# A four-layer transformer kernel: sparse product masked in the expert phase, GpSimd's sums held behind VectorE's, projections begun one attention step sooner

## The chip, the cores and the metric

The kernel runs on one core of a Trainium2 chip, as one program. The metric is the time of one execution on the device in microseconds (us). A core has TensorE (PE, whose weight loads are listed as PEld), VectorE (DVE), ScalarE (ACT), GpSimd (POOL) and SyncE (SP), which issues most DMAs. Each engine takes its instructions in order and waits on semaphores.

## The reference

x is 4 blocks of 512 tokens with 512 features, float32. Four layers follow each other, each as x + layernorm(f(layernorm(x))):

```python
x = x + ln(attention(ln(x)))     # 32 heads, 8 key/value heads, rotary, causal
x = x + ln(moe(ln(x)))           # 16 experts of 128, top 2, and a shared one of 512
x = x + ln(sparse(ln(x)))        # gelu(x @ ((w1.T @ w2.T) * mask) + b2)
x = x + ln(ffn(ln(x)))           # silu(gate) * up, 1376 wide, low-rank terms added
```

## The kernel before

Products that need more precision than one pass are split into a high and a low half of each operand and done as three matmuls (`split_product`, L81 to L83). The program has four phases with a barrier between them.

**Front phase (attention).** Tokens come in 16 tiles of 128, heads in 32 steps (4 chunks of tokens times 8 groups of heads). Six tiles are projected ahead of the steps (`OPENING`); the other ten are projected beside them. `SIDE_AT` lists the steps in which such a tile begins: its norm is turned and its queries are projected in step n (`first_half(n)`), its keys, values and rotation follow in step n + 1 (`second_half(n)`). In the second half ACT copies the highest of three bf16 parts into the buffer `parts` (`part_high`, L314 and L316). The buffer holds one chunk; from tile 4 on the copy first waits, on `qk_out` of the chunk before, until all 15 stores of that chunk have landed in DRAM. `store_parts(c)` issues these from SP's queue, in the steps that `STORE_AT` = (4, 12, 20) names, behind two other things of the step: `load(n + 3)`, and `maxima(n + 1)` (L214), which moves ACT's turned maxima (`max_copy(n + 1)`, L339) into the stack that TensorE reads in the next step. `load(n)` (L207, L209) waits for `qk_out` of its own chunk.

In a step n ACT does eleven exponentials (`exps(n, 0)` to `exps(n, 10)`, L328) of scores that TensorE leaves in two banks (`scoresT`, L633). Between them stand, by hand, `max_copy(n + 1)` behind the sixth, `v_copy` behind that, and `part_high` behind the ninth. TensorE's `scoresT(n + 1, 0)` waits until `exps(n, 9)` is done. On DVE `remainder` (L446) needs `part_high`, and the last two `maxima` (L455) of the step stand behind it.

**Output phase.** The output product, two layernorms, and the router.

**Expert phase.** The 4096 token slots are sorted into `TILES` = 47 tiles of one expert each. A tile is gathered (L1069, POOL), turned, multiplied (L1229), gated, multiplied again (L1243), and copied to `y` (L1192, DVE, `result`), which has two buffers; SP stores them (L1049), and `result(i)` waits for the store of tile i - 2. DVE does `product(i)` (L1186), then `result(i - 1)`; TensorE's `turn_act(i)` waits for `product(i)`, and `gate_up(i + 1)` stands behind it. Behind the second turned tile SP issues the loads of `xc` (2 x 1 MB) and `w12` (1 MB, the unmasked product w1.T @ w2.T, made in the front phase). Ahead of the tiles, ACT and DVE split the first shared unit's weights into `first_halves`. In SBUF these lie where `mask` lies.

**Back phase.** 60 units (`UNIT_STEPS`) of gate, up and down products, of the shared expert and then of the last layer. In unit k DVE makes the low half of the gate and up weights of unit k + 1 (L1645, two inputs in SBUF), the low half of the down weights (L1649), and the product of gate and up (L1762); TensorE's gate product of unit k + 1 waits for the first of them. Beside the units run the chunks' layernorms and sums at fixed distances from `MIX_AT` = (5, 12, 26, 37). In unit 12 two chunks meet: VectorE does `pair_sums` of chunk 1 (L1714, four before the gated product and four behind its low half), and GpSimd does x + row of chunk 0 (L1513, four sums of 128x512). At its start SP issues seven loads, waits for `up_done` of unit 0, loads the mask over `first_halves`, and goes on to `xc` of chunk 1 and to the units' weights. Behind unit 1 DVE multiplies `w12` by the mask into `w_masked`; ACT and DVE split that behind units 2 and 3.

Of the kernel before, what the change touches and what calls it, by code (L numbers as in the profile page):

```python
# [21 lines left out]
P = 128  # L22
D = 512
# [26 lines left out]
SIDE_AT = (0, 1, 4, 6, 8, 10, 12, 14, 16, 18)  # L50
# [947 lines left out]
def expert_phase(nc, s, m, dram):  # L998
# [5 lines left out]
    with ExitStack() as ctx:  # L1004
# [34 lines left out]
        @block.sync  # L1039
        def _(sp):  # L1040
            for lo, hi in ((0, LATE // 2), (LATE // 2, LATE)):
                sp.dma_start(m.experts[:, lo:hi], dram.experts[:, lo:hi]).then_inc(s.experts_in, 16)
            sp.wait_ge(s.slot_turned, 2)
            for h in range(2):
                sp.dma_start(m.xc[:, 0, h].rearrange("p k n -> p (k n)").bitcast(F32), dram.xnT[h, :, 0]).then_inc(s.xc_in[0], 16)
            sp.dma_start(m.w12, dram.w12.rearrange("p (k n) -> p k n", k=KD)).then_inc(s.product_in, 16)
            for i in range(TILES):
                sp.wait_ge(s.slot_y, i + 1)
                sp.dma_start(dram.slot_y[i * P:(i + 1) * P, :], y[i % 2][:]).then_inc(s.y_out[i % 2], 16)  # L1049
# [23 lines left out]
        def _(a):  # L1073
# [28 lines left out]
            for i in range(TILES):  # L1102
                gate(i)
                if i + 1 < TILES:
                    turned(i + 1)
                act_turned(i)

        @block.vector
        def _(v):
# [69 lines left out]
            v.wait_ge(s.split_gh, 1)  # L1179
            nc.vector.tensor_tensor(m.first_halves[:, 1], m.first_g, m.first_halves[:, 0], ALU.subtract).then_inc(s.split_gl, 1)  # L1180
# [145 lines left out]
def back_phase(nc, s, m, dram):  # L1326
# [6 lines left out]
    with ExitStack() as ctx:  # L1333
# [28 lines left out]
        masked, a_raw = high("w_masked", [P, KD, D]), high("lora_a_raw", [LORA_ROWS, 3, D])  # L1362
# [22 lines left out]
        def _(sp):  # L1385
# [59 lines left out]
            sp.wait_ge(s.up_done, 1)  # L1445
            sp.dma_start(m.mask, dram.mask.rearrange("(k p) n -> p k n", p=P)).then_inc(s.mask_in, 16)
# [36 lines left out]
        def _(pool):  # L1483
# [14 lines left out]
            for k in range(UNIT_STEPS):  # L1498
# [25 lines left out]
        def _(a):  # L1524
# [96 lines left out]
            for k in range(UNIT_STEPS):  # L1621
# [20 lines left out]
        def _(v):  # L1642
# [134 lines left out]
            for k in range(UNIT_STEPS):  # L1777
                step(k)
                if k == 1:
                    v.wait_ge(s.product_in, 16)  # L1780
                    v.wait_ge(s.mask_in, 16)
                    for j in range(KD):
                        nc.vector.tensor_tensor(masked[:, j, :], m.w12[:, j, :], m.mask[:, j, :], ALU.mult).then_inc(s.w_masked, 1)
# [4 lines left out]
                if k == 3:  # L1788
                    for j in range(KD):
                        v.wait_ge(s.w_high, j + 1)  # L1790
                        nc.vector.tensor_tensor(al[:, j, :], masked[:, j, :], ah[:, j, :], ALU.subtract).then_inc(s.w_low, 1)
# [130 lines left out]
class Semaphores:  # L1922
# [27 lines left out]
    def last_phases(self, sem):  # L1950
# [8 lines left out]
        self.split_gh, self.split_gl = (sem(n) for n in "split_gh split_gl".split())  # L1959
        self.product_in, self.mask_in = (sem(n) for n in "product_in mask_in".split())  # L1960

    def back_phases(self, sem):
# [6 lines left out]
        self.w_masked, self.w_high, self.w_low, self.b2_in = (sem(n) for n in "w_masked w_high w_low b2_in".split())  # L1969
# [126 lines left out]
```

## Time and profile before

| what | value |
|---|---|
| time, median of 3 runs (lowest to highest) | 1347.0 us (1346.88 to 1349.91) |
| time of the profiled execution | 1340.62 us |
| its span in the trace | 1338.9 us |
| mean granted TensorE clock | 0.968 |
| PE busy | 1233.7 us (92%), 7019 matmuls |
| DVE, ACT, POOL busy | 759.9 us (57%), 588.0 us (44%), 302.8 us (23%) |
| DMA | 202.59 MB, mean 151 GB/s |

The page cuts the span into 40 slices. Attention lies from about 70 to 457 us, the output phase to about 555, the expert phase to about 750, the back phase to the end. TensorE is the busy engine in all of them but at the phases' edges. The granted clock is given as a share of full speed: 1.00 is 2.4 GHz, 0.50 is 1.2 GHz.

### The profile page before, as it was taken

What the parts mean: (1) busy time and instruction counts of PE and PEld (TensorE: products, weight loads), DVE (VectorE), ACT (ScalarE), POOL (GpSimd) and SP (SyncE); (2) the same over time, 40 slices, a digit from 0 to 9 for tenths busy, and PEclk for the clock granted to TensorE, in tenths of its full rate; (3) what the DMA queues carried; (4) which work ended last, traced back from release to release, by engine and by line L of the source; (5) the groups of instructions that cost most, each with busy time, mean ns of one, the idle gap of its engine ahead of it and who ended that gap; (6) DMA issues with size and microseconds to landing.
All of it is one profiled execution on the core that took longest, in us unless ns stands there. A gap on an engine that the chain in (4) does not pass through costs nothing. (4 is left out here: it accounts for less than half of the span.)

```text
span 1338.9 us, 19892 instructions
## 1 busy us (share of the span) xinstructions
PE 1233.7 (92%) x7019; PEld 886.8 (66%) x7019; DVE 759.9 (57%) x1570; ACT 588.0 (44%) x1111; POOL 302.8 (23%) x328
## 2 busy tenths in 40 slices
PE   5889999999899789479999999989999999999997
PEld 4545555555345467356666678868888888888886
DVE  5577777777687288632222367496675525523313
ACT  2145655655566544223333246474543343442212
POOL 3313323323222133132222113150300320300100
PEclk9989999999899799679999999989999999999999
DMA  6251311411444224554444675235676565544562
GB/s 237 71 138 32 117 46 31 117 46 40 126 135 124 71 95 189 239 196 146 154 143 154 214 263 189 79 107 210 200 277 233 184 208 186 189 167 171 199 230 98
DMA packets 102512, 202.59 MB, mean 151 GB/s; under 512 B 12112, under 2 KB 52592, under 8 KB 99856
## 3 DMA queue, kind: packets, MB, share of 16 engines
q1 hardware_dynamic: 96096, 180.60, 39.4%
q0 software_dynamic: 6320, 20.71, 5.3%
q8 instruction: 59, 0.97, 0.3%
q14 instruction: 37, 0.30, 0.1%
HBM read 144.13 MB, written 56.89 MB: 150 GB/s over the span
## 5 line engine op out<-in xcount | busy, mean ns | idle before, releaser
L455 DVE TENSOR_REDUCE row_max<-ps_banks 128x1 f32<-128x512 f32 (+3 forms) x352 | 214.6, 638 | 72.9 <-PE ps_banks L615 70.9
L328 ACT ACTIVATE weightsT<-ps_banks 128x512 f32<-128x512 f32 (+1 forms) x352 | 183.0, 563 | 122.9 <-PE ps_banks L633 121.4
L614 PE MATMUL ps_banks<-k_stack,q_stack 96*128 96x256 bf16 (+3 forms) x512 | 140.2, 308 | 5.1 <-DMA k_stack<-k_stack 3.7
L633 PE MATMUL ps_banks<-q_stack,k_stack 98*128 98x256 bf16 (+3 forms) x512 | 130.0, 306 | 12.3 <-DMA q_stack<-maxT 7.6
L257 POOL TENSOR_SCALAR_AFFINE_SELECT weightsT<-weightsT 128x512 f32<-128x512 f32 x128 | 79.9, 636 | 235.5 <-ACT weightsT L328 235.5
L1762 DVE TENSOR_TENSOR act<-silu,ps_up 128x512 f32<-128x512 f32 x60 | 41.2, 686 | 152.2 <-PE ps_up L83 109.1
L1229 PE MATMUL slot_ps_g<-experts,slot_xT 128*128 x376 | 95.3, 397 | 7.7 <-issue 1.7
L615 PE MATMUL ps_banks<-causal,ident 128*128 128x128 bf16 x512 | 101.1, 223 | 0.0
L1601 ACT ACTIVATE silu<-ps_gate 128x512 f32<-128x512 f32 x60 | 35.9, 599 | 147.5 <-PE ps_gate L83 147.5
L81 PE MATMUL ps_gate<-xc,gate_up_h 128*128 128x512 f32 x236 | 94.7, 401 | 6.0 <-DVE gate_up_l L1645 6.0
L643 PE MATMUL ps_banks<-weightsT,v_pad 128*32 128x512 f32 (+3 forms) x1024 | 97.4, 453 | 1.1 <-POOL weightsT L257 1.1
L81 PE MATMUL ps_down<-down_h,act_h 128*128 128x512 f32 x240 | 95.8, 399 | 0.0
L1229 PEld LDWEIGHTS slot_ps_g<-experts,slot_xT 128*128 128x128 f32 x376 | 68.7, 193 | 40.8 <-issue 33.1
L633 PEld LDWEIGHTS ps_banks<-q_stack,k_stack 98*128 98x128 bf16 x512 | 42.4, 98 | 79.3 <-ACT weightsT L328 30.2
L83 PE MATMUL ps_gate<-xc,gate_up_l 128*128 128x512 f32 x236 | 93.7, 397 | 0.0
L83 PE MATMUL ps_down<-down_h,act_l 128*128 128x512 f32 x240 | 93.7, 390 | 0.0
L82 PE MATMUL ps_gate<-xc,gate_up_h 128*128 128x512 f32 x236 | 93.5, 396 | 0.0
L82 PE MATMUL ps_down<-down_l,act_h 128*128 128x512 f32 x240 | 93.4, 389 | 0.0
L81 PE MATMUL ps_up<-xc,gate_up_h 128*128 128x512 f32 x236 | 93.1, 394 | 0.0
L83 PE MATMUL ps_up<-xc,gate_up_l 128*128 128x512 f32 x236 | 92.0, 390 | 0.0
L82 PE MATMUL ps_up<-xc,gate_up_h 128*128 128x512 f32 x236 | 91.9, 389 | 0.0
L1608 ACT CAST act_h<-act 128x512 fp32r<-128x512 f32 x60 | 37.3, 621 | 101.1 <-DVE act L1762 100.8
(264 smaller groups left out, 2524.1 us busy)
## 6 DMA issues: line engine op xcount, KB each, us to landing
gate_up_h<-folded_g SPq DMA_DIRECT2D x33, 512.0 KB, 3.4
gate_up_l<-folded_g SPq DMA_DIRECT2D x33, 512.0 KB, 4.5
slot_y<-slot_y SPq DMA_DIRECT2D x47, 256.0 KB, 2.9
down_h<-folded_d SPq DMA_DIRECT2D x33, 256.0 KB, 2.7
down_l<-folded_d SPq DMA_DIRECT2D x33, 256.0 KB, 3.1
xc<-xnT SPq DMA_DIRECT2D x8, 1024.0 KB, 7.9
experts<-in_experts SPq DMA_DIRECT2D x10, 756.0 KB, 4.5
q_parts<-qkT_parts SPq DMA_DIRECT2D x48, 128.0 KB
```

Source lines behind the costliest of these rows:

```text
L81: nc.tensor.matmul(out, wh, xh, start=first, stop=False)
L82: nc.tensor.matmul(out, wh, xl, start=False, stop=False)
L83: return nc.tensor.matmul(out, wl, xh, start=False, stop=last)
L257: nc.gpsimd.affine_select(out=weights(n, j)[:, :, 0:P], in_=weights(n, j)[:, :, 0:P], compare_op=ALU.is_ge, fill=0.0, base=0, pattern=[[0, ...
L328: nc.scalar.activation(weights(n, j)[:, hs[0]:hs[-1] + 1, 0:w], scoreT_bank(n, r)[:, 0:len(hs) * w].rearrange("p (h n) -> p h n", n=w), AC ...
L455: nc.vector.tensor_reduce(row_max[n % 2][:, at:at + (len(hs) - 1) * TPB + 1:TPB], score_bank(n, k)[:, 0:len(hs) * w].rearrange("p (h n) -> ...
L614: nc.tensor.matmul(out[:, o * w:(o + 1) * w], qs[n % BUF][0:KS, h, i * P:(i + 1) * P], ks[n % BUF][0:KS, 0:w], start=True, stop=False)
L615: last = nc.tensor.matmul(out[:, o * w + i * P:(o + 1) * w], m.ident16[:], m.causal[:], start=False, stop=True)
L633: last = nc.tensor.matmul(scoreT_bank(n, r)[:, o * w:(o + 1) * w], ks[n % BUF][0:KM, j * P:(j + 1) * P], qs[n % BUF][0:KM, h, j * P:T], st ...
L643: last = nc.tensor.matmul(ps_o[h * HB:(h + 1) * HB, j * P:T], m.v_pad[:, n // HKV * TPB + j, n % HKV, :], weights(n, j)[:, h, 0:T - j * P] ...
L1229: last = nc.tensor.matmul(ps_g[:, i % 2, 0:2 * INTER], xT[i % 2][:, k, :], m.experts[:, bass.ds(w + k * 2 * INTER, 2 * INTER)], start=k == ...
L1762: nc.vector.tensor_tensor(act[:], silu[:], ps_u[:], ALU.mult).then_inc(s.product, 1)
```

## The change

It does three things. `SIDE_AT` becomes (0, 1, 3, 5, 7, 9, 11, 13, 15, 17): tiles 8 to 15 are projected one step earlier; `STORE_AT` stays. The mask is loaded in the expert phase, right behind `w12` and ahead of the stores of `y`; DVE masks `w12` in place at tiles 19 to 22, one quarter each, and the first unit's halves, which need the mask's place, are made at tile 25 (ACT) and tile 27 (DVE). And in unit 12 of the back phase GpSimd waits until all eight pair sums of chunk 1 are done before it begins its four.

```diff
-SIDE_AT = (0, 1, 4, 6, 8, 10, 12, 14, 16, 18)
+SIDE_AT = (0, 1, 3, 5, 7, 9, 11, 13, 15, 17)
...
             sp.dma_start(m.w12, dram.w12.rearrange("p (k n) -> p k n", k=KD)).then_inc(s.product_in, 16)
+            sp.dma_start(m.mask, dram.mask.rearrange("(k p) n -> p k n", p=P)).then_inc(s.mask_in, 16)
...
-            a.wait_ge(s.weight_at, 1)
-            a.wait_ge(s.g_in[0], 16)
-            nc.scalar.copy(m.first_halves[:, 0], m.first_g).then_inc(s.split_gh, 1)
+            def first_unit_high():
+                a.wait_ge(s.w_masked, KD)
+                a.wait_ge(s.g_in[0], 16)
+                nc.scalar.copy(m.first_halves[:, 0], m.first_g).then_inc(s.split_gh, 1)
...
+                if i == TILES // 2 + 2:
+                    first_unit_high()
                 gate(i)
...
+            def masked_product(j):
+                v.wait_ge(s.product_in, 16)
+                v.wait_ge(s.mask_in, 16)
+                nc.vector.tensor_tensor(m.w12[:, j, :], m.w12[:, j, :], m.mask[:, j, :], ALU.mult).then_inc(s.w_masked, 1)
...
+                if 0 <= i - TILES // 2 + KD < KD:
+                    masked_product(i - TILES // 2 + KD)
+                if i == TILES // 2 + 4:
+                    first_unit_low()
                 product(i)
...
-            sp.wait_ge(s.up_done, 1)
-            sp.dma_start(m.mask, dram.mask.rearrange("(k p) n -> p k n", p=P)).then_inc(s.mask_in, 16)
             load_xc(1)
...
                 c = mixing(k, 7)
+                if c is not None and mixing(k, 0) is not None:
+                    pool.wait_ge(s.paired, (2 * mixing(k, 0) + 2) * TPB)
...
-                    for j in range(KD):
-                        nc.vector.tensor_tensor(masked[:, j, :], m.w12[:, j, :], m.mask[:, j, :], ALU.mult).then_inc(s.w_masked, 1)
```

The order in which the instructions stand shows where they went. The first place is ACT in attention step 4, from the copy of the turned maxima (L339) on. Before, no part is copied in that step:

```order
L339 COPY maxT<-ps_banks 32x128 [waits max_in3,maxT_turned]
L304 CAST qkv_xh<-ps_banks 128x512 [waits kv_done,a1_tr]
L328 ACTIVATE weightsT<-ps_banks 128x384 [waits weighted,scoresT] x2
L328 ACTIVATE weightsT<-ps_banks 128x2x256 [waits weighted,scoresT] x2
L328 ACTIVATE weightsT<-ps_banks 128x4x128 [waits weighted,scoresT]
```

After, in the same step:

```order
L339 COPY maxT<-ps_banks 32x128 [waits max_in3,maxT_turned]
L308 COPY v_pad<-ps_banks 128x8x16 [waits rope_k]
L328 ACTIVATE weightsT<-ps_banks 128x384 [waits weighted,scoresT] x2
L328 ACTIVATE weightsT<-ps_banks 128x2x256 [waits weighted,scoresT]
L314 CAST qkT_parts<-ps_banks 128x4x128 [waits q_turned,qk_out1]
L316 CAST qkT_parts<-ps_banks 128x128 [waits k_turned]
L328 ACTIVATE weightsT<-ps_banks 128x2x256 [waits weighted,scoresT]
```

Tile 8's `part_high` (L314, L316), which waits for chunk 1's stores (`qk_out1`), moved from step 5 into step 4, the step in which SP issues these stores. Tile 12's moves from step 13 into step 12 in the same way, with `qk_out2`; SP's order in the attention is unchanged.

The second place is SP's queue from the start of the expert tiles to the start of the back phase. Before:

```order
L1045 DMA xc<-xnT 128x2048
L1046 DMA acc<-w 128x2048
L1049 DMA slot_y<-slot_y 128x512 [waits slot_y] x47
L1004 UNCONDITIONAL_BRANCH
L1384 UNCONDITIONAL_BRANCH [waits barrier_Pool_Activation_PE_DVE_SP_release]
L1389 DMA raw_g<-in_moe_gate_up 128x4x256 [waits y_out1,y_out0]
L1393 DMA raw_d<-in_moe_down 128x512
L1389 DMA wo_raw<-in_moe_gate_up 128x4x256 [waits split_gl]
L1441 DMA lora_a_raw<-in_lora_shared 96x1536
L1442 DMA b<-in_b 128x512
```

After:

```order
L1045 DMA xc<-xnT 128x2048
L1046 DMA acc<-w 128x2048
L1047 DMA acc<-in_mask 128x4x512
L1050 DMA slot_y<-slot_y 128x512 [waits slot_y] x47
L1004 UNCONDITIONAL_BRANCH
L1400 UNCONDITIONAL_BRANCH [waits barrier_Pool_Activation_PE_DVE_SP_release]
L1405 DMA raw_g<-in_moe_gate_up 128x4x256 [waits y_out1,y_out0]
```

The load of the mask (1 MB, L1047) now stands ahead of the 47 stores of `y`.

The third place is the same queue a little further on, behind the low-rank loads (L1425, L1441). Before:

```order
L1425 DMA lora_b_raw_12434<-in_lora_unit 96x384
L1446 DMA acc<-in_mask 128x4x512 [waits up_done]
L1429 DMA xc<-xnT 128x2048 x2
L1389 DMA raw_g<-in_moe_gate_up 128x4x256 [waits split_gl]
L1393 DMA wo_raw<-in_moe_down 128x512 [waits split_dl]
```

After:

```order
L1441 DMA lora_b_raw_12447<-in_lora_unit 96x384
L1445 DMA xc<-xnT 128x2048 x2
L1405 DMA raw_g<-in_moe_gate_up 128x4x256 [waits split_gl]
L1409 DMA wo_raw<-in_moe_down 128x512 [waits split_dl]
L1405 DMA wo_raw<-in_moe_gate_up 128x4x256 [waits split_gl]
```

The mask and the wait for `up_done` are gone from ahead of `xc` and of the fourth unit's weights (`raw_g`).

## Rows read from the trace of the kernel before

**Rows 1.** windows view, attention loop: busy us and (x instructions) of each engine, PEclk, DMA, GB/s

```profile
120.00:160.00 40.00, 38.58 (x341) 21.86 (x339) 31.08 (x65) 23.98 (x52) 13.60 (x18) 1.00 0.33 98
```

**Rows 2.** timeline of SP's queue around the first store of parts: start us, us, engine, line

```profile
139.13 1.16 SPq L214 DMA_DIRECT2D q_stack<-maxT  x2
...
151.01 0.64 SPq L196 DMA_DIRECT2D k_stack<-qkT_parts  x1
155.07 1.95 SPq L207 DMA_DIRECT2D q_stack<-q_parts  x3
```

**Rows 3.** the same view at the second store

```profile
238.62 1.15 SPq L214 DMA_DIRECT2D q_stack<-maxT  x2
...
253.76 1.29 SPq L207 DMA_DIRECT2D q_stack<-q_parts  x3
```

**Rows 4.** timeline of ACT one step later, with [idle before <-releaser]

```profile
151.34 0.25 ACT L339 COPY maxT<-ps_banks 32x128 bf16<-32x128 bf16 x1
...
156.81 0.58 ACT L314 CAST qkT_parts<-ps_banks 128x512 bf16<-128x512 f32 x1 [0.68 <-PE ps_banks L598]
```

**Rows 5.** timeline of PE at the step that follows

```profile
160.62 0.39 PE L633 MATMUL ps_banks<-q_stack,k_stack 98*128 98x512 bf16 x1 [1.41 <-DMA q_stack<-maxT]
```

**Rows 6.** list of waits, PE, from 80 to 460 us: total, times, longest

```profile
PE ps_banks L633 <- DMA q_stack<-maxT: 7.6, 3, 5.7
```

**Rows 7.** timeline of PE after the third store, and one step on

```profile
357.20 0.61 PE L633 MATMUL ps_banks<-q_stack,k_stack 98*128 98x512 bf16 x1 [5.67 <-DMA q_stack<-maxT]
...
363.00 0.23 PE L621 MATMUL ps_banks<-ident,max_hl 128*32 128x128 bf16 x1
...
368.58 0.38 PE L633 MATMUL ps_banks<-q_stack,k_stack 98*128 98x512 bf16 x1
...
372.34 0.23 PE L621 MATMUL ps_banks<-ident,max_hl 128*32 128x128 bf16 x1
```

**Rows 8.** windows view just after that wait

```profile
358.00:360.00 2.00, 2.00 (x13) 0.61 (x11) 1.59 (x4) 1.04 (x2) 0.00 (x0) 0.50 0.48 129
```

**Rows 9.** timeline of SP's queue at the start of the expert tiles

```profile
589.00 18.20 SPq L1049 DMA_DIRECT2D slot_y<-slot_y  x6
```

**Rows 10.** timeline of DVE there

```profile
596.70 0.69 DVE L1192 COPY slot_y<-slot_ps_y 128x512 f32<-128x512 f32 x1 [2.07 <-DMA slot_y<-slot_y]
597.86 0.29 DVE L1186 TENSOR_TENSOR slot_act<-slot_silu,slot_ps_g 128x128 f32<-128x128 f32 x1 [0.47 <-ACT slot_silu L1093]
```

**Rows 11.** windows view there

```profile
592.00:596.00 4.00, 3.87 (x17) 2.80 (x18) 0.79 (x2) 1.31 (x4) 1.06 (x2) 1.00 1.00 348
```

**Rows 12.** list of waits of the whole trace

```profile
DVE slot_act L1186 <- ACT slot_silu L1093: 91.2, 47, 6.0
```

**Rows 13.** timeline of ACT at the fourth unit of the back phase

```profile
774.50 1.05 ACT L1535 CAST gate_up_h<-raw_g 128x1024 fp32r<-128x1024 f32 x1 [7.56 <-DMA raw_g<-in_moe_gate_up]
```

**Rows 14.** timeline of PE there

```profile
776.86 0.50 PE L81 MATMUL ps_gate<-xc,gate_up_h 128*128 128x512 f32 x1 [1.87 <-DVE gate_up_l L1645]
```

**Rows 15.** windows view there

```profile
776.00:780.00 4.00, 3.14 (x10) 2.47 (x11) 3.29 (x5) 2.52 (x6) 0.00 (x0) 0.75 0.58 177
780.00:784.00 4.00, 4.00 (x16) 3.24 (x15) 2.99 (x3) 2.70 (x5) 2.02 (x2) 0.82 0.38 117
```

**Rows 16.** timeline of DVE in units 12 to 14 of the back phase

```profile
870.68 2.74 DVE L1714 SCALAR_TENSOR_TENSOR acc<-pairs,pair_weight,acc 128x512 f32<-128x512 f32 x4
...
875.31 5.86 DVE L1714 SCALAR_TENSOR_TENSOR acc<-mix_xl,pair_weight,acc 128x512 f32<-128x512 f32 x4
...
883.75 1.19 DVE L1645 TENSOR_TENSOR gate_up_l<-wo_raw,gate_up_h 128x1024 fp32r<-128x1024 f32 x1
...
890.80 2.02 DVE L1645 TENSOR_TENSOR gate_up_l<-raw_g,gate_up_h 128x1024 fp32r<-128x1024 f32 x1
```

**Rows 17.** timeline of PE there

```profile
884.99 0.79 PE L81 MATMUL ps_gate<-xc,gate_up_h 128*128 128x512 f32 x1 [3.64 <-DVE gate_up_l L1645]
...
896.44 0.66 PE L1844 MATMUL ps_spare<-ident,acc 128*128 128x128 f32 x4 [0.85 <-DVE acc L1704]
```

More of the change, by code:

```diff
@@ L1177, in _, with first_unit_low @@
             nc.vector.tensor_tensor(m.pair_weight[:, 1, :], wgt[:, 0, :], m.pair_weight[:, 0, :], ALU.mult).then_inc(s.top_weight, 1)
-            v.wait_ge(s.split_gh, 1)
-            nc.vector.tensor_tensor(m.first_halves[:, 1], m.first_g, m.first_halves[:, 0], ALU.subtract).then_inc(s.split_gl, 1)
+            def masked_product(j):
+                v.wait_ge(s.product_in, 16)
+                v.wait_ge(s.mask_in, 16)
+                nc.vector.tensor_tensor(m.w12[:, j, :], m.w12[:, j, :], m.mask[:, j, :], ALU.mult).then_inc(s.w_masked, 1)
+            def first_unit_low():
+                v.wait_ge(s.split_gh, 1)
+                nc.vector.tensor_tensor(m.first_halves[:, 1], m.first_g, m.first_halves[:, 0], ALU.subtract).then_inc(s.split_gl, 1)
             def product(i):
@@ L1361, in back_phase @@
         top[0] = shared
-        masked, a_raw = high("w_masked", [P, KD, D]), high("lora_a_raw", [LORA_ROWS, 3, D])
+        top[0] += P * TPB * KD * 4
+        a_raw = high("lora_a_raw", [LORA_ROWS, 3, D])
         ps_g, ps_u = ps("ps_gate", [P, T]), ps("ps_up", [P, T])
@@ L1627, in _ @@
                     for j in range(KD):
-                        a.wait_ge(s.w_masked, j + 1)
-                        nc.scalar.copy(ah[:, j, :], masked[:, j, :]).then_inc(s.w_high, 1)
+                        nc.scalar.copy(ah[:, j, :], m.w12[:, j, :]).then_inc(s.w_high, 1)
             nc.scalar.preload_act_table(ACT.Sqrt)
@@ L1778, in _ @@
                 step(k)
-                if k == 1:
-                    v.wait_ge(s.product_in, 16)
-                    v.wait_ge(s.mask_in, 16)
-                    for j in range(KD):
-                        nc.vector.tensor_tensor(masked[:, j, :], m.w12[:, j, :], m.mask[:, j, :], ALU.mult).then_inc(s.w_masked, 1)
                 if k == 2:
@@ L1790, in _ @@
                         v.wait_ge(s.w_high, j + 1)
-                        nc.vector.tensor_tensor(al[:, j, :], masked[:, j, :], ah[:, j, :], ALU.subtract).then_inc(s.w_low, 1)
+                        nc.vector.tensor_tensor(al[:, j, :], m.w12[:, j, :], ah[:, j, :], ALU.subtract).then_inc(s.w_low, 1)
                     v.wait_ge(s.b2_in, 16)
@@ L1958, in last_phases @@
         self.slot_aT, self.slot_actT, self.slot_down, self.slot_y = (sem(n) for n in "slot_aT slot_actT slot_down slot_y".split())
-        self.split_gh, self.split_gl = (sem(n) for n in "split_gh split_gl".split())
+        self.split_gh, self.split_gl, self.w_masked = (sem(n) for n in "split_gh split_gl w_masked".split())
         self.product_in, self.mask_in = (sem(n) for n in "product_in mask_in".split())
@@ L1968, in back_phases @@
         self.lora_in, self.lora_ah, self.lora_al, self.paired = (sem(n) for n in "lora_in lora_ah lora_al paired".split())
-        self.w_masked, self.w_high, self.w_low, self.b2_in = (sem(n) for n in "w_masked w_high w_low b2_in".split())
+        self.w_high, self.w_low, self.b2_in = (sem(n) for n in "w_high w_low b2_in".split())
         self.n_stats, self.n_moments, self.n_dev, self.n_rstd, self.n_shift = (sem(n) for n in "n_stats n_moments n_dev n_rstd n_shift".split())
```

## The prediction, made before the changed kernel ran

> **What bounds the kernel now.** I read the page first: TensorE is busy for 92% of the span, so a change counts by what it does to TensorE's idle time and clock. Then the windows view of the attention loop: 38.58 of 40 us busy at full clock, DVE 31.08 [rows 1]. So in the attention any new wait of TensorE goes into the time one to one, and moving work from one step to its neighbour brings nothing by itself. Then the timelines at the three places that the change touches: the store of a chunk's parts in attention, the start of the expert tiles, and the start and unit 12 of the back phase. In each the reader should look at two things: what ended the wait, and what stands behind the waiting instruction.
>
> **Projections one step sooner.** The ten projections cost TensorE, DVE, ACT and POOL the same as before, only one step earlier; that part is worth nothing either way. What moves is a wait. Tile 8's `part_high` on ACT may not overwrite the buffer until chunk 1's 15 stores have landed. SP issues them in step 4, behind the DMA of the maxima (L214). In the trace of before L214 begins at 139.13, the last store is issued at 151.01 and takes 0.64, and the load behind it that waits for the landing goes out at 155.07: the stores are down 15.9 us after L214 [rows 2]. At the second store it is 253.76 - 238.62 = 15.1 us [rows 3]. ACT does not wait for them before, since its `part_high` is one step later. How soon does ACT come to it? L214 starts as ACT's copy of the maxima (L339) ends. In step 5 that copy ends at 151.34 + 0.25 = 151.59, and `part_high` begins at 156.81, 5.2 us later [rows 4]. After the change both are in step 4: ACT comes 5.2 us after the copy, the stores land 15.1 to 15.9 us after it. **ACT stands 9.9 to 10.7 us**, in step 4 and again in step 12.
>
> Behind the waiting copy on ACT is `exps(n, 9)`, and TensorE may not start the next step without it. DVE's `remainder` and its last two maxima wait too, but they are due later than the exponential. TensorE ended step 5 at 160.62 - 1.41 = 159.21 [rows 5], 7.6 us after the copy of the maxima. After the change it can go on when the stores have landed and ACT has done two casts (0.58 and about 0.3) and one exponential of about 0.6, say 1.4 us: 16.5 to 17.3 us after the copy. **TensorE idles 8.9 to 9.7 us each time.**
>
> It then runs slowly for a while. The nearest row is the third store, where TensorE waits 5.67 us today, because the maxima of the next step stand in SP's queue behind a load that waits for the stores. From 357.20 it needs 5.80 us to the turn of the maxima (363.00), and one step on, without a wait, 372.34 - 368.58 = 3.76 us for the same work [rows 7]. The granted clock there is 0.50, the level of 1.2 GHz [rows 8]. So a wait of this kind costs 2.0 us on top; I take that for each of the two (bounds 1 and 2.6).
>
> Something goes as well: at steps 6 and 14 TensorE waits today for the same reason as at the third store, 1.41 us [rows 5] and 7.6 - 5.67 - 1.41 = about 0.5 us [rows 6]. After the change ACT makes the next maxima only after the stores are down, so these two waits vanish. The third store lies in step 20, which had no projection before nor has one now; its 5.67 us stay. Sum for the attention: 2 x 9.3 + 2 x 2.0 - 1.9 = **+20.7 us** (bounds 17.9 and 22.7).
>
> **The mask at the start of the expert tiles.** The first store of `y` is issued at 589.00 [rows 9], behind 3 MB of loads, and DVE's `result(2)` waits for its landing until 596.70 [rows 10]. Now 1 MB (1.05 million bytes) more stands ahead of it. The DMAs moved 348 GB/s there with a share of 1.00 [rows 11]: 3.0 us more, from 2.4 to 3.6. `result(2)` would start at about 599.7, `product(4)` right behind it at 600.4, and in the trace of before that one began at 597.86 [rows 10]. TensorE's `turn_act(4)` and the next gate product wait for it: **2.5 us** of idle, of which nothing is caught up, since the tiles are paced by TensorE. A wait of 1.87 us was enough to bring the clock down elsewhere [rows 14, 15], one of 1.41 was not [rows 5], so I add 1.5 us for the slow clock: **+4.0** (bounds 0, if the stores slip past the mask, and 6).
>
> The trace shows the store seen late behind the loads [rows 9, 10]. The Trainium skill (DMA: Bandwidth & Descriptors, section Queues, rings and completion order) says that each DMA engine takes its descriptors in ring order, but that completion is not first in, first out for one issuing engine, so that a later transfer may be done before an earlier one. By the first half the mask costs the 4.0 above, by the second at most that; the row speaks for the first.
>
> In each tile DVE waits 91.2 / 47 = 1.9 us for ACT's gate [rows 12], and ACT stands still for about as long ahead of it. The masked products (128x512, half the size of the 1.19 us subtraction in [rows 16], so about 0.6 each) and the first unit's halves (1.2 us on DVE by the same row, 1.05 on ACT by [rows 13]) go into these gaps. They are covered, and cost their own length only if a gap is already used up. Ahead of the tiles their absence gains nothing, because TensorE waits there for the gathered rows.
>
> **The start of the back phase.** ACT waits 7.56 us for the fourth unit's weights, until 774.50 [rows 13]; they are queued behind the mask. TensorE waits 1.87 us for what follows from it [rows 14], and its clock is 0.75 and 0.82 in the next two stretches of 4 us [rows 15]: 4 x 0.25 + 4 x 0.18 = 1.7 us. Without the mask the weights are there about 3 us sooner, more than the 1.87 us, so wait and slow clock both go: **-3.6 us** (bounds -1.9 and -4). What is late next there is TensorE itself. DVE's four masked products behind unit 1 stood in idle time; taking them away gains nothing.
>
> **GpSimd held in unit 12.** The second four pair sums take 5.86 us beside GpSimd's sums, the first four alone 2.74 [rows 16]: 3.1 us to be had, and TensorE waits 3.64 us behind them [rows 17]. But GpSimd's sums do not go away. They now run beside `gate_up_l` and `down_l`. Beside such sums `gate_up_l` takes 2.02 instead of 1.19 [rows 16]; `down_l` also has two inputs in SBUF, and I take about 1 us more for it. So 1.9 us are given back and 1.2 us left. TensorE starts unit 14 some 2 us sooner, but a little later it waits for DVE's normalised rows (0.85 us at 896.44 [rows 17]), and DVE is only about 1 us earlier there. TensorE then waits longer in the one place and may lose clock there. I take **-0.8 us** (bounds -2 and +2).
>
> Beside GpSimd's sums a DVE instruction with two SBUF inputs is slowed [rows 16]. The Trainium skill (SBUF — State Buffer, section Who interferes with whom) states that such an instruction and a GpSimd one that reads SBUF exclude each other for a whole instruction; moved sums then block whatever two-input work follows. By that rule each of the two could wait for up to a whole sum, and the saving would be near nothing instead of 1.2 us.
>
> **Sum.** 20.7 + 4.0 - 3.6 - 0.8 = +20.3 us. The profiled execution took 1340.6 us (span 1338.9), so it would take 1360.9; on the median of the runs, 1347.0, that is **1367 us**. The bounds add to +14 and +27, which hardly happen together.
>
> **The rivals.**
> 1. *Half the price.* TensorE's wait is as long, but the clock comes back at once, the stores of `y` slip past the mask, and the attention gives 17.9: 17.9 + 0 - 3.6 - 0.8 = +13.5, 1360 us. For it: TensorE kept its clock after 1.41 us [rows 5]. Against it: [rows 7, 8], for a wait nearer in length. Chance 0.12.
> 2. *Worse.* Each store lands later because the stopped step shifts other DMAs onto it, or the slow clock spreads into DVE's chain: +29 or more, above 1376. Nothing in the trace speaks for it. Chance 0.06.
> 3. *Faster: the stores are down in time.* If the landing came within 7.6 - 1.4 = 6.2 us of the maxima's copy, TensorE would not wait in steps 4 and 12; its two waits of 1.9 us in all would go too, and the rest gives 4.0 - 3.6 - 0.8: -2.3 us; with the mask's loads hidden it is -6.3, 1341 us. It decides at 6.2 us against a measured 15.1 to 15.9, of which SP's issue alone is 11 [rows 2]. Chance 0.03.
> 4. *The move does nothing.* ACT's wait is absorbed, or the back phase gives more: within 0.3%, that is within 4 us of 1347. Chance 0.03.
>
> **How the numbers follow.** The forecast, 1361 to 1376 around 1367, has 0.76. With rival 1 the range goes from 1359 to 1376, which should hold the time 8 times in 10. About 0.3% is what a measurement of this kernel can tell from no change: faster by more than that 0.03, within 0.03, slower by more 0.94.
>
> **What would show it.** In the profile after: ACT's L314 with two waits of about 10 us ended by the DMA of the parts, in steps 4 and 12; TensorE's L633 with about 9 us of idle each, behind ACT, and a granted clock of 0.50 after them; no wait for the maxima at steps 6 and 14. DVE's copy of `y` waiting some 5 us in the third tile. In the back phase no wait of ACT of 7 us for the fourth unit. In unit 12 pair sums of 2.7 us and a shorter wait of TensorE than 3.64. The prediction is wrong if L314 does not wait there, or if TensorE, which I hold for the bound, goes on working through ACT's wait.

## The result, and the profile after

The changed kernel took **1364.4 us**, the median of 4 runs (1362.8 to 1365.1), beside 1346.9 for the kernel before (4 runs, 1346.3 to 1349.9): a ratio of 1.0123, 95% interval 1.0106 to 1.0141, so 17.4 us slower. A second comparison (`after_again`, below) gave 1.0140 (1.0116 to 1.0163). The prediction was 1367, in a range of 1359 to 1376.

The phases can be measured in the trace from marks on TensorE: the third turn of the maxima (L621), which lies early in the attention, ahead of the first step that the change touches; the first turned row tile of the experts; and the first gate product of the back phase. The timeline of PE in the kernel before, at the second and third mark:

```profile
577.75 1.12 PE L1221 MATMUL slot_ps_x<-ident,slot_rows 128*128 128x128 f32 x4 [4.76 <-DMA slot_rows<-xn_rows,slot_token]
...
750.46 0.54 PE L81 MATMUL ps_gate<-xc,first_halves 128*128 128x512 f32 x1 [1.75 <-PEq L1004]
```

The same view of the changed kernel:

```profile
600.79 1.12 PE L1236 MATMUL slot_ps_x<-ident,slot_rows 128*128 128x128 f32 x4 [4.79 <-DMA slot_rows<-xn_rows,slot_token]
...
779.56 0.47 PE L81 MATMUL ps_gate<-xc,first_halves 128*128 128x512 f32 x1 [1.75 <-PEq L1004]
```

| stretch | before | after | difference | forecast |
|---|---|---|---|---|
| start to the third turn of the maxima | 101.4 | 103.0 | +1.6 | 0 |
| rest of the attention, and output phase | 476.4 | 497.8 | +21.4 | +20.7 |
| expert phase | 172.7 | 178.8 | +6.1 | +4.0 |
| back phase | 588.4 | 583.7 | -4.7 | -4.4 |
| span | 1338.9 | 1363.3 | +24.4 | +20.3 |

The traces lie 24.4 us apart and the medians 17.4. The profiled execution of before (1340.6) was quicker than all its other runs then, while that of after (1365.1) lies at its median. A second pair of profiles, `before_again` and `after_again`, differs by 0.1, 20.6, 5.7 and -5.2 us in the four stretches, 21.3 in all. So the 1.6 of the first stretch, which the change doesn't touch, is variation. From the first mark to the last product of the attention (L643) the two pairs give 354.5 to 375.9 us and 355.6 to 376.3, +21.4 and +20.7: the whole difference of the second row lies in the attention.

**Attention.** The timeline of ACT after, at steps 4 and 12 (it answers to [rows 4]):

```profile
159.22 0.59 ACT L314 CAST qkT_parts<-ps_banks 128x512 bf16<-128x512 f32 x1 [10.81 <-DMA k_stack<-qkT_parts]
...
269.20 0.59 ACT L314 CAST qkT_parts<-ps_banks 128x512 bf16<-128x512 f32 x1 [10.84 <-DMA k_stack<-qkT_parts]
```

SP's queue up to the first of them (to [rows 2]):

```profile
143.88 1.16 SPq L214 DMA_DIRECT2D q_stack<-maxT  x2
...
155.24 0.64 SPq L196 DMA_DIRECT2D k_stack<-qkT_parts  x1
159.21 1.29 SPq L207 DMA_DIRECT2D q_stack<-q_parts  x3
```

The list of waits of PE from 80 to 480 us (to [rows 6]):

```profile
PE ps_banks L633 <- ACT weightsT L328: 21.1, 6, 9.2
PE ps_banks L633 <- DMA q_stack<-maxT: 5.9, 1, 5.9
```

And the windows view of the ten us that follow (PE busy is the first number behind the length, PEclk the third from the end):

```profile
160.00:162.00 2.00, 1.38 (x5) 0.65 (x6) 2.00 (x5) 1.56 (x3) 1.23 (x2) 0.50 0.73 194
162.00:164.00 2.00, 2.00 (x12) 0.44 (x11) 1.83 (x5) 1.21 (x2) 0.00 (x0) 0.50 0.20 56
164.00:166.00 2.00, 2.00 (x13) 0.64 (x12) 0.69 (x1) 1.33 (x3) 0.09 (x1) 0.50 0.00 0
166.00:168.00 2.00, 2.00 (x13) 1.25 (x12) 1.16 (x2) 1.50 (x5) 1.91 (x2) 0.82 0.00 0
168.00:170.00 2.00, 2.00 (x18) 0.74 (x17) 1.41 (x3) 1.33 (x3) 0.60 (x1) 1.00 0.02 4
```

The reader should see one chain: the stores are down 159.21 - 143.88 = 15.3 us after the maxima's DMA, ACT's cast starts in the same instant, and TensorE has waited some 9 us for the exponential behind it. Of the three waits for the maxima one is left. Then TensorE runs at 0.50, the level of 1.2 GHz, for five to six us.

**Start of the expert tiles.** Timeline of DVE (to [rows 10]), of PE, and the list of DMAs (its last number is the us from issue to landing):

```profile
624.88 0.69 DVE L1203 COPY slot_y<-slot_ps_y 128x512 f32<-128x512 f32 x1 [7.17 <-DMA slot_y<-slot_y]
```

```profile
625.82 0.47 PE L1252 MATMUL slot_ps_a<-ident,slot_act 128*128 128x128 f32 x1 [3.92 <-DVE slot_act L1197]
626.66 3.78 PE L1244 MATMUL slot_ps_g<-experts,slot_xT 128*128 x8 [0.37 <-issue]
```

```profile
acc<-w SPq DMA_DIRECT2D x1, 1024.0 KB, 10.3
acc<-in_mask SPq DMA_DIRECT2D x1, 1024.0 KB, 15.0
```

VectorE waits 7.17 us where it waited 2.07; TensorE idles 3.92 us, and does the next gate product in 3.78 us instead of 1.99.

**Back phase.** ACT's wait for the fourth unit is shorter (timeline of ACT, to [rows 13]), and TensorE doesn't wait there:

```profile
800.71 1.05 ACT L1551 CAST gate_up_h<-raw_g 128x1024 fp32r<-128x1024 f32 x1 [5.17 <-DMA raw_g<-in_moe_gate_up]
```

In unit 12 the timelines of DVE (to [rows 16]), POOL, and PE (to [rows 17]):

```profile
900.11 2.73 DVE L1729 SCALAR_TENSOR_TENSOR acc<-mix_xl,pair_weight,acc 128x512 f32<-128x512 f32 x4
...
905.42 1.19 DVE L1660 TENSOR_TENSOR gate_up_l<-wo_raw,gate_up_h 128x1024 fp32r<-128x1024 f32 x1
906.53 1.78 DVE L1664 TENSOR_TENSOR down_l<-raw_d,down_h 128x512 fp32r<-128x512 f32 x1
...
914.15 2.03 DVE L1660 TENSOR_TENSOR gate_up_l<-raw_g,gate_up_h 128x1024 fp32r<-128x1024 f32 x1
```

```profile
902.92 6.54 POOL L1529 TENSOR_TENSOR x<-x,acc 128x512 f32<-128x512 f32 x4 [14.81 <-DVE acc L1729]
```

```profile
906.67 0.50 PE L81 MATMUL ps_gate<-xc,gate_up_h 128*128 128x512 f32 x1 [0.51 <-DVE gate_up_l L1660]
...
919.76 1.12 PE L1854 MATMUL ps_spare<-ident,acc 128*128 128x128 f32 x4 [5.11 <-DVE acc L1719]
```

The pair sums fell from 5.86 to 2.73 us and TensorE's wait from 3.64 to 0.51. But its wait for the normalised rows grew from 0.85 to 5.11, and the 0.50 clock now stands behind that one.

### The profile page after: what moved, and what is told of

It reads as the page before. It is cut to its first block, busy times and chain, and to the rows that moved or that the text cites. A ratio compares the mean times of both kernels' runs of the same rounds, so it can differ in the third digit from the quotient of the medians.

```text
span 1363.3 us, 19896 instructions
## 1 busy us (share of the span) xinstructions
PE 1237.9 (91%) x7019; PEld 888.4 (65%) x7019; DVE 757.2 (56%) x1570; ACT 588.4 (43%) x1111; POOL 303.2 (22%) x328
## 4 chain that ended last, share of the span: by engine, by line
PE 50%; DVE 3%; DMA 1%; issue 1%; ACT 1%; ACTq 0%; POOL 0%; DVEq 0%; POOLq 0%
PE slot_ps_g L1244 7%; PE ps_gate L81 4%; PE ps_gate L83 4%; PE ps_gate L82 4%; PE ps_down L81 4%; PE ps_down L83 4%; PE ps_down L82 4%; PE ps_up L81 4%; PE ps_up L82 4%; PE ps_up L83 4%; PE slot_ps_y L1258 3%; PE slot_ps_x L1236 2%; PE ps_spare L1854 1%; PE ps_spare L81 1%; PE ps_spare L83 1%
## 5 line engine op out<-in xcount | busy, mean ns | idle before, releaser
L328 ACT ACTIVATE weightsT<-ps_banks 128x512 f32<-128x512 f32 (+1 forms) x352 | 183.4, 563 | 123.1 <-PE ps_banks L633 121.6
L633 PE MATMUL ps_banks<-q_stack,k_stack 98*128 98x256 bf16 (+3 forms) x512 | 132.0, 310 | 28.7 <-ACT weightsT L328 21.1
L614 PE MATMUL ps_banks<-k_stack,q_stack 96*128 96x256 bf16 (+3 forms) x512 | 143.6, 315 | 5.4 <-DMA k_stack<-k_stack 4.3
L633 PEld LDWEIGHTS ps_banks<-q_stack,k_stack 98*128 98x128 bf16 x512 | 42.5, 98 | 97.1 <-issue 44.1
L643 PE MATMUL ps_banks<-weightsT,v_pad 128*32 128x512 f32 (+3 forms) x1024 | 98.1, 456 | 2.2 <-POOL weightsT L257 2.2
L81 PE MATMUL ps_gate<-xc,gate_up_h 128*128 128x512 f32 x236 | 93.2, 395 | 2.1 <-DVE gate_up_l L1660 2.1
L82 PE MATMUL ps_gate<-xc,gate_up_h 128*128 128x512 f32 x236 | 91.9, 390 | 0.0
```

Source lines behind the costliest of these rows:

```text
L81: nc.tensor.matmul(out, wh, xh, start=first, stop=False)
L82: nc.tensor.matmul(out, wh, xl, start=False, stop=False)
L328: nc.scalar.activation(weights(n, j)[:, hs[0]:hs[-1] + 1, 0:w], scoreT_bank(n, r)[:, 0:len(hs) * w].rearrange("p (h n) -> p h n", n=w), AC ...
L614: nc.tensor.matmul(out[:, o * w:(o + 1) * w], qs[n % BUF][0:KS, h, i * P:(i + 1) * P], ks[n % BUF][0:KS, 0:w], start=True, stop=False)
L633: last = nc.tensor.matmul(scoreT_bank(n, r)[:, o * w:(o + 1) * w], ks[n % BUF][0:KM, j * P:(j + 1) * P], qs[n % BUF][0:KM, h, j * P:T], st ...
L643: last = nc.tensor.matmul(ps_o[h * HB:(h + 1) * HB, j * P:T], m.v_pad[:, n // HKV * TPB + j, n % HKV, :], weights(n, j)[:, h, 0:T - j * P] ...
```

## The experiments

Each run stands beside runs of the kernel before on the same chip: experiments 1 to 4 on one chip, 5 to 8 on a second, 9 to 11 on a third.

**1. `side_only`: the moved projections alone.**

```diff
 (kernel before)
-SIDE_AT = (0, 1, 4, 6, 8, 10, 12, 14, 16, 18)
+SIDE_AT = (0, 1, 3, 5, 7, 9, 11, 13, 15, 17)
```

> The kernel before with the new SIDE_AT alone. Theory A (ACT waits in steps 4 and 12 for the stores of the parts, and TensorE behind it): slower than before by 21 us (19 to 24), ratio 1.0156; TensorE's L633 waits about 9 us twice behind ACT's exponential and the expert and back phases keep their lengths (172.7 and 588.4 us). Theory B (the attention's loss comes from the whole change together, since the profiled execution of before was 6 us quicker than its other runs, and the new order costs some 15 us): slower by 12 to 17 us.

Measured: 1368.2 us, ratio 1.0181 (1.0158 to 1.0204), that is 23 to 24 us slower, at the upper end of what A gave. Its waits of PE between 80 and 480 us:

```profile
PE ps_banks L633 <- ACT weightsT L328: 21.6, 7, 9.7
PE ps_banks L633 <- DMA q_stack<-maxT: 5.8, 1, 5.8
```

From the first mark to the end of the attention it took 376.3 us, 21.8 more than the kernel before. The expert phase took 172.6 us, and the back phase 590.7, 2 us more than in the two profiles of before, which this edit doesn't touch. The attention's whole loss arises by this edit.

**2. `no_side`: the other two parts alone.**

```diff
 (changed kernel)
-SIDE_AT = (0, 1, 3, 5, 7, 9, 11, 13, 15, 17)
+SIDE_AT = (0, 1, 4, 6, 8, 10, 12, 14, 16, 18)
```

> The changed kernel with the old SIDE_AT. Theory A (expert phase +6.1, back phase -4.3, hold about -0.3): slower than before by 1.4 us (0 to 3), ratio 1.001, with 172.7 + 6 us from the first expert tile to the back phase. Theory B (the expert phase's loss in the trace is in part the attention's, whose late end shifts transfers): the expert phase is only 1 to 3 us longer, and the kernel is 2 to 4 us faster than before.

Measured: 1348.9 us, ratio 1.0023 (1.0007 to 1.0039), 3 us slower; the expert phase took 178.3 us and the back phase 584.9. The trace bears A out: +5.6 us in the expert phase and -3.5 in the back phase, so the expert phase's loss is its own. The time alone doesn't show a loss (experiment 8). This trace showed something else. Its attention, in the order of the kernel before, took 5 us more than in that kernel's first profile. PE's timeline at step 14:

```profile
260.55 0.39 PE L633 MATMUL ps_banks<-q_stack,k_stack 98*128 98x512 bf16 x1 [1.62 <-DMA q_stack<-maxT]
```

```profile
260.00:262.00 2.00, 1.45 (x14) 0.68 (x14) 0.75 (x2) 1.02 (x3) 0.00 (x0) 1.00 0.72 202
262.00:264.00 2.00, 2.00 (x20) 0.64 (x12) 1.86 (x5) 1.46 (x4) 0.00 (x0) 0.54 0.15 50
264.00:266.00 2.00, 2.00 (x14) 0.69 (x6) 0.72 (x2) 1.71 (x4) 1.52 (x2) 0.50 0.00 0
266.00:268.00 2.00, 2.00 (x10) 1.48 (x10) 0.62 (x3) 1.05 (x4) 0.48 (x1) 0.50 0.01 2
268.00:270.00 2.00, 2.00 (x13) 0.50 (x12) 1.62 (x3) 0.85 (x2) 0.63 (x1) 0.75 0.01 2
```

The wait that was 0.57 us in the first profile is 1.62 us here, and behind it the clock is at 0.50 for some 6 us. The step takes 15.5 us from this product on, for 12.5 without a slow clock, so the clock cost 3.0 us. In the profile of `before_again` the same wait is 1.12 us and the clock stays at 1.00. The other 2.2 us of the 5 are clock behind the third store, where a wait of 5.8 us cost 4.2 us instead of 2.0.

**3. `stores_sooner`: the stores moved as the projections were.**

```diff
 (changed kernel)
-STORE_AT = (4, 12, 20)
+STORE_AT = (3, 11, 19)
```

> The changed kernel with STORE_AT = (3, 11, 19): the parts of a chunk are stored one step sooner, as its projections are made one step sooner. Theory A (the price is ACT's wait for the landing of the stores): both waits of 9 us and the clock behind them go, and TensorE's 5.9 us for the maxima behind the third store move one step earlier or stay: 21 to 24 us faster than the changed kernel, near 1341. Theory B (what costs is the amount of work that now stands in steps 3, 11 and so on beside the scores): less than 8 us faster than the changed kernel.

Measured: 1340.5 us, ratio 0.9961 (0.9945 to 0.9976): 5 us faster than before and some 22 to 24 faster than the changed kernel. Its timeline of ACT at the place of the first long wait, and its waits of PE:

```profile
150.17 0.58 ACT L314 CAST qkT_parts<-ps_banks 128x512 bf16<-128x512 f32 x1 [0.68 <-PE ps_banks L598]
```

```profile
PE ps_banks L633 <- DMA q_stack<-maxT: 3.4, 1, 3.4
...
PE ps_banks L633 <- ACT weightsT L328: 2.8, 5, 1.3
```

The same work stands in the same steps, and ACT doesn't wait for a DMA. That settles the cause: the landing of the stores, not the load of the steps.

**4. `mask_later`: the mask behind the ninth store of `y`.**

```diff
 (changed kernel)
-            sp.dma_start(m.mask, dram.mask.rearrange("(k p) n -> p k n", p=P)).then_inc(s.mask_in, 16)
             for i in range(TILES):
                 sp.wait_ge(s.slot_y, i + 1)
                 sp.dma_start(dram.slot_y[i * P:(i + 1) * P, :], y[i % 2][:]).then_inc(s.y_out[i % 2], 16)
+                if i == 8:
+                    sp.dma_start(m.mask, dram.mask.rearrange("(k p) n -> p k n", p=P)).then_inc(s.mask_in, 16)
```

> The changed kernel with the mask's load behind the ninth store of y, no longer ahead of the first. Theory A (1 MB ahead of the first stores holds result(2), and TensorE behind it): 6 us (4 to 7) faster than the changed kernel; VectorE's wait in the third tile is 2.1 us again instead of 7.2, and the back phase keeps its gain of 4.3 us. Theory B (the transfer only moves the wait to a later store): within 2 us of the changed kernel, with a like wait of VectorE some tiles on.

Measured: 1359.2 us, ratio 1.0113 (1.0093 to 1.0133). Against the changed kernel's 1.0123 and 1.0140 that is 1 to 4 us faster, which the intervals don't separate. The trace does. The expert phase took 172.5 us (178.8 and 178.2 in the two profiles of the changed kernel, 172.7 before), the back phase kept 583.4, and the third tile reads:

```profile
620.39 0.69 DVE L1204 COPY slot_y<-slot_ps_y 128x512 f32<-128x512 f32 x1 [2.48 <-DMA slot_y<-slot_y]
```

VectorE shows one more wait for a store, 1.09 us in the next tile, and none behind the mask, which is issued at 640.86. B falls, and A's 6 us are there in the phase.

**5. `after_again`: the changed kernel beside the next three.**

> The changed kernel once more, on the chip of the three runs beside it. Theory A (the parts add up: attention +22 as between the traces of before and of side_only, expert phase +6, back phase -5 to -7): ratio to before 1.015 to 1.018. Theory B (the parts don't add up: side_only was slower than the whole change): 1.011 to 1.013 again, as in the first comparison.

Measured: 1366.3 us, ratio 1.0140 (1.0116 to 1.0163), between the two and inside neither of the spans given. `side_only` on another chip was slower (1.0181) than the whole change here. The trace of `side_only` reaches the experts at 601.1 us and that of `after_again` at 604.3, with the same 376.3 us in the attention, so they don't show there what would make it so. Whether the rest is the chip, or chance, stays open.

**6. `no_hold`: without GpSimd's wait.**

```diff
 (changed kernel)
-                if c is not None and mixing(k, 0) is not None:
-                    pool.wait_ge(s.paired, (2 * mixing(k, 0) + 2) * TPB)
```

> The changed kernel without GpSimd's wait in unit 12. Theory A (of the 3 us that the pair sums gain, GpSimd's sums give nearly all back to what stands behind): 0.3 us (-1 to 2) slower than the changed kernel, not to be told apart; pair sums of 5.9 us beside GpSimd's and a wait of TensorE of some 3.6 us in unit 12. Theory B (the hold is worth its 3 us): 2 to 4 us slower.

Measured: 1368.3 us, ratio 1.0156 (1.0133 to 1.0179), 2 us above `after_again` with intervals that overlap. Its VectorE has the old sums back:

```profile
896.45 5.86 DVE L1727 SCALAR_TENSOR_TENSOR acc<-mix_xl,pair_weight,acc 128x512 f32<-128x512 f32 x4
```

On TensorE the stretch from the last gate product ahead of these sums to the second one behind them (873.03 to 899.55 in the first profile of before) takes 26.5 us here and in both profiles of before, and 26.1 in both profiles of the changed kernel. So the hold gains 0.4 us in the trace. The run alone doesn't exclude B; experiment 9 does.

**7. `both`: experiments 3 and 4 together.**

> The changed kernel with STORE_AT = (3, 11, 19) and with the mask's load behind the ninth store of y. Theory A (the two repairs are independent): 22 + 6.3 = 28 us faster than the changed kernel, 10 to 12 us faster than before, near 1335. Theory B (they overlap, or the clock takes a share back): 4 to 7 us faster than before, no more than stores_sooner alone.

Measured: 1335.6 us, ratio 0.9919 (0.9898 to 0.9940): 11 us faster than before, as A has it, and 0.42% (5.7 us) below `stores_sooner`. The mask's 6 us, which `mask_later` alone left unclear in the times, show here.

**8. `before_again`: a second profile of the kernel before.**

> The kernel before once more, for a second profile of it. Theory A (its first profiled execution was one with little time at the slow clock): span 1342 to 1347, the same waits at the same places, with the difference in stretches where the granted clock is lower than in the first profile. Theory B (that profile had shorter waits): the same span difference, but with longer waits of TensorE for DMAs.

Measured: span 1344.8 us. It lies 5.9 us above the first: 1.5 up to the third turn of the maxima, 4.3 between that and the experts, 0.1 in the later phases. The waits of PE in the attention:

```profile
PE ps_banks L633 <- DMA q_stack<-maxT: 8.0, 3, 5.7
...
PE ps_banks L633 <- ACT weightsT L328: 3.0, 6, 1.3
```

They add 0.4 us only, so B falls. Of the 4.3 us, 1.1 lie in the attention and 3.2 in the output phase, which took 125.1 us for 121.9. This fits A: near its start the windows view gives a clock of 0.75 and then 1.00 from 462 to 470 us in the first profile, and of 0.50 throughout in this one. The 14 profiles of all kernels have this phase at 121.7 to 122.5 us (eight), 123.1 (one) or 124.6 to 125.1 (five), and which it is doesn't follow the kernel. Two profiles can therefore differ by 3 us for this phase alone. The same kernel against itself gave 1.0015 (1.0002 to 1.0028), so an interval that misses 1 by so little says nothing.

**9. `both_split` and `both_split_no_hold`.** In `both` one wait for the maxima is left, at the third store (timeline of PE):

```profile
345.11 0.61 PE L633 MATMUL ps_banks<-q_stack,k_stack 98*128 98x512 bf16 x1 [4.15 <-DMA q_stack<-maxT]
```

Fifteen stores take SP 11.3 us there, in a step of 9.35 us. `store_parts` gets a range of stores:

```diff
 (both)
-                if n in STORE_AT:
+                if n in STORE_AT[:2]:
                     store_parts(STORE_AT.index(n) + 1)
+                if n == STORE_AT[2]:
+                    store_parts(3, 0, 8)
+                if n == STORE_AT[2] + 1:
+                    store_parts(3, 8, 15)
```

> The kernel both, with the third chunk's 15 stores split: eight in step 19 and seven in step 20, so that they fit beside the other DMAs of a step of 9.35 us. Theory A (TensorE's wait of 4.2 us for the maxima at the third store comes from 11.3 us of issue on SP's queue in a step of 9.35 us): that wait falls below 0.5 us and the slow clock behind it goes: 5 to 6 us faster than both, near 1330. Theory B (load(24) behind the second half waits for the landing with the maxima behind it): a wait of 2 to 4 us one step later, and the same time as both.

`both_split_no_hold` is this kernel without GpSimd's wait, the two lines of experiment 6.

> The kernel both_split without GpSimd's wait in unit 12. Theory A (the hold gives back nearly all that it gains): 0.4 us (-1 to 1.5) slower than both_split, not to be told apart. Theory B (the hold is worth 3 us): 2 to 4 us slower.

Measured: 1330.8 us, ratio 0.9890 (0.9871 to 0.9908), and 1330.6 us, 0.9887 (0.9868 to 0.9905). The windows view of `both_split` there, where `both` had 0.50 and 0.69 behind its wait:

```profile
340.00:344.00 4.00, 4.00 (x43) 2.09 (x36) 3.50 (x8) 2.33 (x5) 1.22 (x2) 1.00 0.68 213
344.00:348.00 4.00, 3.89 (x34) 1.47 (x33) 3.07 (x6) 3.19 (x8) 1.27 (x2) 1.00 0.43 126
348.00:352.00 4.00, 4.00 (x43) 2.77 (x42) 3.14 (x7) 2.15 (x4) 0.98 (x2) 1.00 0.20 51
```

No wait of L633 for a DMA is left. The spans of `both` and `both_split` differ by 6.3 us (1333.2 and 1326.9), which the wait of 4.15 and the clock behind it, 2.2, make up; the ratios differ by 4 us, with intervals that overlap. The hold makes no difference: 0.2 us between the medians of six runs each (1328.7 to 1332.1 with it, 1329.0 to 1331.4 without), where B gave 2 to 4. These two are the fastest versions, 1.1% below the kernel before.

**10. `before_max_first`: a miss.**

```diff
 (kernel before)
-                if n + 3 < ATT:
-                    load(n + 3)
                 if n + 1 < ATT:
                     maxima(n + 1)
+                if n + 3 < ATT:
+                    load(n + 3)
```

> The kernel before, with the maxima ahead of the load in each attention step on SP's queue, so that no load that waits for stores stands ahead of them. Theory A (the short waits for the maxima at steps 6 and 14 cost TensorE its clock in some executions, as in no_side, where 1.6 us of waiting was followed by 7 us at 0.50): the waits of 1.4 and 0.6 to 1.6 us go and the third falls from 5.7 to 2 or 4 us: 3 us (lengths and clock at the third) plus 2 to 3 us on the mean, ratio 0.995 to 0.997. Theory B (the waits count for their length alone): 2 to 4 us faster, ratio 0.997 to 0.9985.

Measured: 1367.2 us, ratio 1.0157 (1.0133 to 1.0182), 21 us slower where both theories said faster. Its waits of PE:

```profile
PE ps_banks L614 <- DMA k_stack<-k_stack: 17.7, 11, 3.6
...
PE ps_banks L633 <- DMA q_stack<-maxT: 3.1, 1, 3.1
```

The two short waits for the maxima are gone and the third is 3.1 us, but the loads now go out about 6 us later in every step, behind ACT's turned maxima, and TensorE waits eleven times for them. A new wait took the place of the old. What the short waits cost on the mean is not answered by it.

**11. `mask_contig`: the mask's load with longer runs.**

```diff
 (changed kernel)
-            sp.dma_start(m.mask, dram.mask.rearrange("(k p) n -> p k n", p=P)).then_inc(s.mask_in, 16)
+            sp.dma_start(m.mask, dram.w12.rearrange("p (k n) -> p k n", k=KD)).then_inc(s.mask_in, 16)
```

> The changed kernel, in which the load of the mask reads the 1 MB of w12 once more, in one contiguous run of 8 KB for each partition in place of four runs of 2 KB. What is multiplied is therefore w12 by itself and not by the mask. Theory A (the mask's rows of 2 KB make its transfer slower than w12's): VectorE's wait in the third tile falls from 7.2 to about 5 us, and the expert phase from 178.5 to some 176 us. Theory B (it is the bytes ahead of the stores alone): wait and phase stay at 7.2 and 178.5 us.

This kernel leaves out the mask: its product is `w12` by itself, so its result is not the reference's. Measured: 1366.8 us, ratio 1.0156 (1.0123 to 1.0189); VectorE's wait in the third tile 6.56 us, the expert phase 178.5 us. The wait lies among those of the five profiles with the real mask at this place (6.22 to 7.17). B holds: it is what stands ahead of the stores, not how long its rows are.

## Why the prediction was right, and where it was not

**Attention, +20.7.** Right in its mechanism, and near in size. ACT stood 10.8 us where 9.9 to 10.7 were given, and the stores were down 15.3 us after the maxima's DMA, inside 15.1 to 15.9. TensorE idled 9.1 and 9.2 us for 9.3. The two short waits for the maxima vanished and the third stayed. The slow clock was mis-sized: 21.4 less 18.3 of waiting, plus 1.9, leaves 5.0 us, or 2.5 for each wait, where I took 2.0 from the third store (the bound was 2.6). Step by step it is the same: the two steps behind the waits take 15.20 and 14.85 us from TensorE's restart, for 12.47 without a wait (`stores_sooner`), so 2.7 and 2.4 us. `stores_sooner` shows that the landing was the cause.

**The mask, +4.0.** This is the step that failed in size: +6.1 and +5.7 in the two pairs of profiles, and -6.3 when `mask_later` took it back. The term took 1 MB at 348 GB/s for 3.0 us more, `result(2)` 3.0 later for it, and 2.5 us of idle for TensorE. Measured: VectorE waits 5.1 us longer (7.17 for 2.07), TensorE idles 3.9 us, and the clock takes about 2 us instead of 1.5. The mask landed 15.0 us after its issue and `w12`, issued half a us ahead of it, 10.3, so 5.2 us lie between the two. The list of DMA queues for these 5.2 us (618.46 to 623.62) shows how the rate, 329 GB/s in all, was shared:

```profile
q1 hardware_dynamic: 676, 1.31, 78.6%
q0 software_dynamic: 107, 0.37, 19.8%
```

q1 has SP's DMAs, the mask and behind it the first stores; q0 has the tiles' gathers, which POOL issues every 3.5 us. 1.31 MB in 5.2 us are 253 GB/s for SP's queue. I had given the whole rate to the bytes that were new; at 253 GB/s the mask's 1.05 million bytes are 4.1 us, an estimate that leaves 1.0 of the 5.1 us open. The Trainium skill (DMA: Bandwidth & Descriptors, section Queues, rings and completion order) says that each DMA engine goes round the queue rows it has work for, packet by packet. This fits the split of the rate between q1 and q0 above. The stores did not slip past the mask, as had been weighed ahead of the run: the first one landed 1.2 us behind it.

**The start of the back phase, -3.6.** Right in kind. TensorE's wait and the slow clock behind it are gone, ACT's wait has fallen from 7.56 to 5.17 us (the weights are there 2.9 us sooner, as taken), and the sixth gate product starts 40.2 and 40.0 us after the first one, where it was 44.5 and 44.8: -4.3 to -4.9, a little past the bound of -4. The masked products in the expert tiles cost nothing to be seen: with the mask out of the stores' way the phase is 172.5 us for 172.7.

**GpSimd's hold, -0.8.** Right in kind, with one step that did not come. The sums fell to 2.73 us and `down_l` was slowed (1.78 for 0.68, 1.1 us as taken), but `gate_up_l` kept its 1.19 us, where 2.0 had been taken. So TensorE started unit 14 3.1 us sooner and not some 2. It came to nothing further on: TensorE waits there for VectorE's normalised rows, and these are only 1.5 us sooner (21.3 us after the last gate product ahead of the sums, for 22.8). TensorE's wait for them grew by 4.3 us, and the 0.50 clock behind it takes 1.1 of the 1.5. What is left is 0.4 us in the trace, and nothing to be told from zero in the times.

The single instructions show who waited. Beside each other, a pair sum and one of GpSimd's (timelines of DVE and POOL before):

```profile
875.98 1.78 DVE L1714 SCALAR_TENSOR_TENSOR acc<-mix_xl,pair_weight,acc 128x512 f32<-128x512 f32 x1
875.47 1.74 POOL L1513 TENSOR_TENSOR x<-x,acc 128x512 f32<-128x512 f32 x1 [12.16 <-ACT acc L1563]
```

And after, the first of GpSimd's sums, beside nothing with two inputs in SBUF, and the third, beside `gate_up_l`:

```profile
902.92 1.30 POOL L1529 TENSOR_TENSOR x<-x,acc 128x512 f32<-128x512 f32 x1 [14.81 <-DVE acc L1729]
905.44 2.32 POOL L1529 TENSOR_TENSOR x<-x,acc 128x512 f32<-128x512 f32 x1
```

`gate_up_l` began at 905.42, 0.02 us ahead of that third sum: it kept its length, and the sum took 1.0 us more. `down_l` began at 906.53, in the middle of the sum, and ended 0.55 us after it. The Trainium skill (SBUF — State Buffer, section Who interferes with whom) has a VectorE instruction with two inputs in SBUF contend with a GpSimd one that reads SBUF, under an exclusive lock. The trace agrees: beside each other the pair sums and GpSimd's end in turns, one of each in 1.7 us, where they take 0.7 and 1.3 alone. By that rule I had weighed a saving near nothing, because each of the two low halves could wait for a whole sum. The result lies near nothing, but on another path: one of them waited, for 1.1 us, and VectorE's rows and TensorE's clock took the rest.

**The sum.** +20.3 forecast, +24.4 and +21.3 between the profiles, +17.4 and +19.7 between the medians of the runs. The bounds of the four terms add to +12 and +29, and not to +14 and +27 as the prediction has it. Two things offset the undersized terms. I added the sum to the median 1347.0, though it was worked out from an execution of 1340.6 that was quicker than every run. And the short waits that I let vanish for 1.9 us can cost more than their length: `no_side` paid 1.6 us of waiting and 3.0 us of clock for one of them. The changed kernel has none of them, which may be why its 8 runs spread less (1362.8 to 1367.8) than the 59 of before in all comparisons (1341.8 to 1351.0), though more runs spread wider by themselves. That link is argued, not shown; `before_max_first` was to test it and did not.

**The rivals.** The faster case (landing within 6.2 us) fell by 15.3 us measured; half the price fell by some six us at 0.50 behind each wait and by the stores that waited for the mask. "Worse" (above 1376) and "the move does nothing" fell by the 1364.4 us.

## What to carry to other kernels

When a producer is moved one step earlier, move the drain of its buffer too, and put that drain where the issue queue has room: one number in `STORE_AT` made the loss of 17 us a gain of 5, and splitting the last drain brought 6 more in the trace. A load put ahead of a stream of small stores costs at least its bytes over the share of the rate that its queue gets, not over the whole rate; put it behind the first stores if its user comes later. When work is held back so that a critical instruction runs alone, look for the next thing that TensorE waits for: here it was the rows behind it, and the gain stopped there. And profile the baseline twice before adding a forecast to its median, since here two profiles of one kernel differ by 5.9 us.

## What the runs showed of the hardware

- A wait of TensorE for the maxima of 1.62 us was followed by about 6 us at a granted clock of 0.50; waits of 1.18, 1.12, 0.57 and 1.41 us [rows 5] were not.
- Behind a wait of 5.5 to 6.3 us the slow clock lengthened the step by 1.9 to 2.2 us in eight profiles and by 4.2 in `no_side`. Behind eleven waits of 8.7 to 9.8 us it was 1.8 to 3.0, and behind a twelfth 4.4 (`mask_contig`). So a wait's length says little of its price in clock.
- 1 MB in four runs of 2 KB for each partition and in one run of 8 KB held the stores behind it for about as long (6.22 to 7.17 and 6.56 us of VectorE's wait).
- While SP's queue and GpSimd's gathers both had work, 329 GB/s were split into 253 and 72.
- One pair sum of VectorE takes 0.7 us alone and one sum of GpSimd 1.3; side by side they go in turns and take 1.7 us together. The one that starts first keeps its length (1.19 us for `gate_up_l`, begun 0.02 us ahead), and the other waits.
